# Splitting the attention probabilities and V into bf16 pairs

**Profile.** One profiled execution on the slowest core, in us unless ns is written; L12 is line 12 of the kernel. 1 busy time (PEld: TensorE's weight loads), 2 busy tenths in 40 slices (PEclk: granted clock), 3 DMA queues, 4 the chain that ended last, 5 costly groups with the idle time before them and its releaser, 6 DMA issues. The chain is left out here.

```text
span 7370.6 us, 63623 instructions; the slowest of 8 cores (7317.6 to 7370.6 us)
## 1 busy us (share of the span) xinstructions
PE 4949.3 (67%) x21894; PEld 2383.3 (32%) x21894; DVE 2298.1 (31%) x2917; ACT 1501.4 (20%) x2439; POOL 368.2 (5%) x620
## 2 busy tenths in 40 slices
PE   1666329997898856685777773588888853226677
PEld 1222114443343334332334331244434422112222
DVE  4100260001111123103332204555545546663310
ACT  4455420000000012002222200222222223310000
POOL 0111000000111100000000000000000000000000
PEclk9877659998999977787888886799999975558899
DMA  7899612111111121212111121433333249625555
GB/s 231 282 305 304 218 58 62 55 49 45 40 35 39 40 64 54 62 59 82 44 52 39 42 83 60 166 129 129 130 128 129 100 147 283 169 79 130 138 130 130
DMA packets 665415, 832.71 MB, mean 113 GB/s; under 512 B 434960, under 2 KB 518032, under 8 KB 608144
## 3 DMA queue, kind: packets, MB, share of 16 engines
q1 hardware_dynamic: 468368, 501.45, 22.8%
q0 software_dynamic: 49792, 268.47, 10.8%
q10 hardware_dynamic: 146944, 58.73, 2.9%
HBM read 702.66 MB, written 125.83 MB: 112 GB/s over the span
## 5 line engine op out<-in xcount | busy, mean ns | idle before, releaser
L1193 PE MATMUL PS_SC<-AF 128*128 128x512 bf16 x2048 | 805.2, 393 | 61.2 <-PEq L1123 61.2
L1199 PE MATMUL PS_SC<-AF 128*128 128x512 bf16 x2048 | 802.9, 392 | 0.0
L841 PE MATMUL PS_C<-AF 128*128 128x512 f32 (+3 forms) x768 | 414.3, 630 | 344.5 <-ACT AF L912 341.7
L595 PE MATMUL PS_D<-AF 128*128 128x512 bf16 x2304 | 539.3, 397 | 149.8 <-ACT AF L615 149.8
L595 PE MATMUL PS_C<-AF 128*128 128x512 bf16 x2304 | 534.8, 394 | 100.7 <-ACT AF L615 69.6
L1551 PE MATMUL PS_SC<-AF 128*128 128x512 bf16 x2048 | 514.5, 403 | 87.1 <-DMA AF<-TOUT 52.5
L690 PE MATMUL PS_C<-AF 128*128 128x512 bf16 x1536 | 343.5, 384 | 143.1 <-DVE AF L665 143.1
L178 ACT ACTIVATE AF<-AF 128x2048 f32<-128x2048 f32 x192 | 366.4, 1909 | 292.2 <-DMA AF<-wgv 189.7
L595 PEld LDWEIGHTS PS_D<-AF 128*128 128x128 bf16 x2304 | 232.6, 101 | 451.1 <-issue 202.4
L560 DVE CAST AF<-AF 128x2048 bf16<-128x2048 f32 x32 | 39.3, 1228 | 1055.1 <-PE PS_D L595 1012.1
L808 PE MATMUL PS_SC<-AF 128*128 128x512 f32 (+1 forms) x640 | 312.3, 624 | 78.4 <-DMA AF<-Qscr 54.3
(11 more groups left out here) (157 smaller groups left out, 5514.2 us busy)
## 6 DMA issues: line engine op xcount, KB each, us to landing
AF<-wgv POOLq DMA_DIRECT2D x128, 1024.0 KB, 9.1
AF<-wgv SPq DMA_DIRECT2D x128, 1024.0 KB, 5.0
AF<-wout POOLq DMA_DIRECT2D x64, 1024.0 KB, 8.1
AF<-wout SPq DMA_DIRECT2D x64, 1024.0 KB, 7.2
AF<-TOUT SPq DMA_DIRECT2D x512, 128.0 KB, 2.8
AF<-wo SPq DMA_DIRECT2D x128, 256.0 KB, 6.6
HMID<-AF POOLq DMA_DIRECT2D x128, 256.0 KB, 2.7
TOUT<-AF ACTq DMA_DIRECT2D x128, 256.0 KB, 6.1
```

The lines of the kernel that those rows point to most:

```text
L595: _pe_last = te.matmul(ps, self.bap(2 * wb[h % 2] + c * 128, [[1, 128]]), self.bap(2 * xb + c * ncols + grp * 512, [[1, 512]]), start=(c = ...
L841: te.matmul(self.PS_C.ap()[:, qlo * 128:512], self.af(VB0 + (h % 3) * 2048 + kt * 128, 128), self.af(PTB0 + (kt % 2) * 512 + qlo * 128, 51 ...
L1193: te.matmul(psv, self.bap(2 * AQ1T + c * 1024 + qt * 128, [[1, 128]]), self.bap(2 * (TT0 + mp * 8192) + c * 512, [[1, 512]]), start=(c == ...
L1199: _l = te.matmul(psg, self.bap(2 * AQ1T + c * 1024 + qt * 128, [[1, 128]]), self.bap(2 * (TT0 + mp * 8192 + 4096) + c * 512, [[1, 512]]), ...
```

**Timings so far.**

| what | value |
| --- | --- |
| time, median of 2 runs | 7773.38 us (7669.93 to 7876.83) |
| the profiled execution's own time | 7372.19 us |
| span of its slowest core | 7370.6 us |
| span of the 8 cores | 7317.6 to 7370.6 us |
| PE, DVE, ACT, POOL busy | 67%, 31%, 20%, 5% |
| DMA engines, mean share busy in 2900 to 3300 us | 20% |
| P·V matmuls (L841), busy in all | 414.3 us |
| PE idle before them, ended by ACT's copy (L912) | 341.7 us |
| granted clock, 2020 to 2560 us (V projection) | 0.92 |
| granted clock, 3300 to 3700 us (attention, s = 1) | 0.80 |

**Reference program.**

```python
Q = split_heads(Xn @ Wq + bq)
K = split_heads(Xn @ Wk + bk)
V = split_heads(Xn @ Wv + bv)
scores = jnp.einsum('bhqd,bhkd->bhqk', Q, K) / jnp.sqrt(jnp.float32(D_HEAD))
scores = jnp.where(causal, scores, jnp.float32(-jnp.inf))
A = jax.nn.softmax(scores, axis=-1)
AV = jnp.einsum('bhqk,bhkd->bhqd', A, V)
return AV.swapaxes(-2, -3).reshape(X.shape[:-1] + (D_MODEL,)) @ Wo + bo
```

**Change tried.** V is stored as two bf16 tensors, the rounded value and the rest. DVE does this in three operations per tile (addition, rounding, subtraction), in an order in which the addition of one tile lies between the other two of the tile before it. The probabilities are split in the same way: the exponential goes to a buffer PX of three slots, and DVE writes the high part Ph and the rest Pm. Both are transposed in bf16, copied together, and P·V is three bf16 matmuls. The scale of the scores goes into Q, so that one small DVE operation per score block is gone. DVE's list for a head is put in a new order.

```diff
+                    ev_op(0)                  # PSUM + bias, waits for PE's tile tk
+                    for tk in range(1, 16):
+                        evh_op(tk - 1)        # high part
+                        ev_op(tk)
+                        evm_op(tk - 1)        # rest; then_inc(DV): PE and the store wait for it
+                    evh_op(15)
+                    v.wait_ge(self.sems["VH"], mk["eh", 15])
+                    evm_op(15)
...
-                    for qt in range(4):
-                        dv_prog.append(("bias", h, qt))
-                        dv_prog.append(("norm", h, qt))
+                    for kind, qt in [("bTT", 0), ("bRed", 0),
+                                     ("bTT", 1), ("bRed", 1), ("rcp", 0),
+                                     ("bTT", 2), ("bRed", 2), ("rcp", 1),
+                                     ("Ph", 0),
+                                     ("bTT", 3), ("bRed", 3), ("rcp", 2),
+                                     ("Ph", 1), ("Pm", 0),
+                                     ("rcp", 3), ("Ph", 2), ("Pm", 1),
+                                     ("Ph", 3), ("Pm", 2), ("Pm", 3)]:
+                        dv_prog.append((kind, h, qt))
...
                             if kt == 0:
-                                te.wait_ge(self.sems["DV"], DVn[("norm", h, 3)])
+                                te.wait_ge(self.sems["DV"], DVn[("Pm", h, 3)])
...
                                 _l = te.transpose(
-                                    ps[:, qt * 128:(qt + 1) * 128],
-                                    self.af(PB0 + (h % 2) * 8192 + qt * 2048
-                                            + kt * 128, 128),
-                                    self.C_id.ap())
+                                    psb[:, qt * 128:(qt + 1) * 128],
+                                    self.bap(base + kt * 128, [[1, 128]]),
+                                    self.C_idb.ap())
+                                _l = te.transpose(
+                                    psb[:, 512 + qt * 128:512 + (qt + 1) * 128],
+                                    self.bap(base + 2048 + kt * 128, [[1, 128]]),
+                                    self.C_idb.ap())
...
+                            te.matmul(self.PS_C.ap()[:, qlo * 128:512], vh, pth,
+                                      start=(kt == 0), stop=False)
+                            te.matmul(self.PS_C.ap()[:, qlo * 128:512], vh, ptm,
+                                      start=False, stop=False)
+                            te.matmul(self.PS_C.ap()[:, qlo * 128:512], vm, pth,
+                                      start=False, stop=(kt == nkt - 1)
...
-                            v.tensor_scalar(self.TMP.ap()[:, 5:6],
-                                            self.TMP.ap()[:, 4:5],
-                                            ISQ, None, ALU.mult,
-                                            ALU.bypass).then_inc(self.inc("DV", 1), 1)
...
-                            sc.wait_ge(self.sems["DV"], DVn[("bias", h, qt)])
-                            sc.activation(self.af(PB0 + (h % 2) * 8192 + qt * 2048, rng),
+                            sc.wait_ge(self.sems["DV"], DVn[("bRed", h, qt)])
+                            war = (h, 0) if qt == 3 else (h - 1, 3 if qt == 0 else qt)
+                            if ("Pm",) + war in DVn:
+                                sc.wait_ge(self.sems["DV"], DVn[("Pm",) + war])
+                            sc.activation(self.af(PX + (qt % 3) * 2048, rng),
                                           self.PS_SC.ap()[:, 0:rng], ACT.Exp,
...
-                            sc.copy(self.af(PTB0 + (kt % 2) * 512 + qlo * 128,
-                                            512 - qlo * 128),
-                                    ps[:, qlo * 128:512]
-                                    ).then_inc(self.inc("AC", 1), 1)
+                            psrc = bass.AP(pst, qlo * 64,
+                                           [[512, 128], [256, 2], [1, ncl // 2]]
+                                           ).bitcast(BF16)
+                            sc.copy(self.bap(2 * (PTB0 + (kt % 2) * 512)
+                                             + qlo * 128, [[512, 2], [1, ncl]]),
+                                    psrc).then_inc(self.inc("AC", 1), 1)
```

More of the change, by code:

```diff
@@ L60, in __init__ @@
         self.Kscr = dram("Kscr", [H, DH, S], kind=skind)
-        self.Vscr = dram("Vscr", [H, S, DH], kind=skind)
+        self.VscrH = dram("VscrH", [H, S, DH], BF16, kind=skind)
+        self.VscrM = dram("VscrM", [H, S, DH], BF16, kind=skind)
         self.Qscr = dram("Qscr", [H, DH, T], kind=skind)
@@ L71, in __init__ @@
         self.C_bq = fx("C_bq", H)
+        self.C_bqs = fx("C_bqs", H)
         self.C_bk = fx("C_bk", H)
@@ L96, in __init__ @@
         self.PARTS = fx("PARTS", 392)
+        self.EVHt = nc.alloc_sbuf_tensor("EVHt", [128, 1024], BF16)
+        self.EVMt = nc.alloc_sbuf_tensor("EVMt", [128, 1024], BF16)
         self.PS_SC = nc.alloc_psum_tensor("PS_SC", [128, 2048], F32)
@@ L384, in _ @@
             def _(v):
+                if is_q:
+                    v.tensor_scalar(self.C_bqs.ap(), self.C_bq.ap(), ISQ, None,
+                                    ALU.mult, ALU.bypass)
                 m = {}
@@ L536, in p2_proj @@
         wsrc = self.wq if is_q else self.wk
-        bias = self.C_bq if is_q else self.C_bk
+        bias = self.C_bqs if is_q else self.C_bk
+        evsc = ISQ if is_q else 1.0
         dst_scr = self.Qscr if is_q else self.Kscr
@@ L615, in _ @@
                         sc.activation(ev, ps, ACT.Identity, bias=bias.ap()[:, h:h + 1],
-                                      scale=1.0).then_inc(self.inc("AE", 1), 1)
+                                      scale=evsc).then_inc(self.inc("AE", 1), 1)
                         sc.wait_ge(self.sems["AE"], self.cnt["AE"])
@@ L668, in _, with ev_op @@
                             ALU.add, ALU.subtract).then_inc(self.inc("DV", 1), 1)
-                    for tk in range(16):
+                    mk = {}
+                    def ev_op(tk):
                         idx = oc * 16 + tk
@@ L672, in _, with evh_op, evm_op @@
                         sp = f"G{idx % 2}"
-                        v.wait_ge(self.sems[sp], c0[sp] + 64 * (idx // 2))
+                        v.wait_ge(self.sems[sp], c0[sp] + 128 * (idx // 2))
                         ps = (self.PS_C if idx % 2 == 0 else self.PS_D).ap()
-                        ev = self.af(EV2 + (idx % 2) * 512, 512)
-                        v.tensor_tensor(ev, ps, self.af(OF_BV + oc * 512, 512),
-                                        ALU.add).then_inc(self.inc("DV", 1), 1)
+                        mk["ev", tk] = self.vmark(v.tensor_tensor(
+                            self.af(EV2 + (idx % 2) * 512, 512), ps,
+                            self.af(OF_BV + oc * 512, 512), ALU.add))
+                    def evh_op(tk):
+                        v.wait_ge(self.sems["VH"], mk["ev", tk])
+                        mk["eh", tk] = self.vmark(v.tensor_copy(
+                            self.EVHt.ap()[:, (tk % 2) * 512:(tk % 2) * 512 + 512],
+                            self.af(EV2 + (tk % 2) * 512, 512)))
+                    def evm_op(tk):
+                        v.wait_ge(self.sems["VH"], mk["eh", tk])
+                        v.scalar_tensor_tensor(
+                            self.EVMt.ap()[:, (tk % 2) * 512:(tk % 2) * 512 + 512],
+                            self.af(EV2 + (tk % 2) * 512, 512), 0.0,
+                            self.EVHt.ap()[:, (tk % 2) * 512:(tk % 2) * 512 + 512],
+                            ALU.add, ALU.subtract).then_inc(self.inc("DV", 1), 1)
+                    ev_op(0)
[6 more added lines that the diff above has]
+                    evm_op(15)
             @blk.tensor
@@ L707, in _ @@
                             h = oc * 4 + j
-                            self.dma(gp, self.Vscr.ap()[h, tk * 128:(tk + 1) * 128, :],
-                                     ev[:, j * 128:(j + 1) * 128], sp)
+                            self.dma(gp,
+                                     self.VscrH.ap()[h, tk * 128:(tk + 1) * 128, :],
+                                     self.EVHt.ap()[:, (idx % 2) * 512 + j * 128:
+                                                    (idx % 2) * 512 + (j + 1) * 128],
+                                     sp)
+                            self.dma(gp,
+                                     self.VscrM.ap()[h, tk * 128:(tk + 1) * 128, :],
+                                     self.EVMt.ap()[:, (idx % 2) * 512 + j * 128:
+                                                    (idx % 2) * 512 + (j + 1) * 128],
+                                     sp)
     def p3_attn(self):
@@ L714, in p3_attn @@
         KB0, VB0, QB0, PTB0, MASKS = 24576, 28672, 34816, 35840, 36864
+        PX = 38912
         X1B, WOB, X0B = 0, 8192, 24576
@@ L785, in _ @@
                             sy.wait_ge(self.sems["PE"], PEn[("PV", h - 3, nkt - 1)])
```

(109 more changed lines are left out.)

**Estimate beforehand.** Where the change acts no engine was taken to be full; PE waits for a chain of others. The terms 90 + 133 + 62 - 50 + 30 gave +265 us, so 8040 us, with a range of 7780 to 8200 us.

**After the run.** Run time went up by 4.3%.

The changed kernel is slower: 7985.82 us, median of 11 runs (7698.86 to 8168.30), against 7589.69 us for the kernel before in the same comparison (10 runs, 7377.26 to 7876.83). The ratio is 1.0434 with a 95% interval of 1.0413 to 1.0455, about 320 us. A die time is the median span of a die's four cores, and for a kernel the median over the dies within 1% of its fastest one: 7345 us before, 7684 us after.

The account below looks back on a forecast made before the run.

Parts of the forecast that it names:

- The projection of V: V tiles: PE sits out one addition and one subtraction after each, 1.6 us on 14 tiles of 4 column blocks, +90 us.
- The fourth exponential: Attention, second half: it waits about 2.6 us for a reciprocal, high part and low part before its shared buffer is free.
- The passes left after the last exponential: Turn between heads, second half: five passes, 8.7 us with the reciprocal, before the next transposes, which came after 3.0 us.
- The two attention stages: Both halves: +133 us in the second, +62 us in the first, 50 us taken off, +30 us for the clock.
- the give-back: P·V and score blocks: bf16 saves about 104 us, a dropped DVE operation some 30; doubled copy eats most, leaving 50 us.
- The clock: PE: longer gaps mean more time at the lower clock, +30 us, an estimate.
- The strongest other way: Whole kernel: passes and tile wait hidden, matmul gain and dropped operation counted in full, 7640 us; chance of faster 0.07.

**Why the prediction was right.**

The forecast was slower by 265 us, at 8040 us with a range of 7780 to 8200 us; measured were 7985.82 us and a ratio of 1.0434, which is about 320 us. The main cause is where DVE's new passes stand in its list, ahead of what PE and ACT wait for. With the V tiles and the attention passes put in another order, and no work taken away, the kernel took 7459 us instead of 7684 us (7345 us before): 225 of 339 us. These are die times, the median span of a die's four cores, as are the gains of whole kernels below; stages and waits are those of core 5.

- The projection of V was to lose 90 us, because the signal for a tile had moved behind the addition of the next one. PE waited 56 times 1.61 us for it, 90.4 us, where 1.6 us were forecast. The whole stage lost 119 us, some 30 us more, of which 12 us are a longer wait for the weights at the start of the column blocks (103.5 to 115.7 us) and 8 us more PE busy time (671.6 to 679.7 us). With the three operations put one after another the stage took 805 us instead of 914 us (795 us before).
- The fourth exponential was to wait 2.6 us more for the buffer that it shares with the first block. PE's wait behind it went from 4.99 us to 7.56 us. With that one pass moved ahead the kernel took 52 us less.
- The passes left after the last exponential were to put off the next head's transposes from 3.0 to 8.7 us. They came 8.9 us after it, and PE's wait for DVE there rose from 16.5 to 169.9 us in all. With the passes spread over the head, which moves the pass of the step above as well, it fell to 92.6 us and the kernel took 137 us less.
- The two attention stages were to lose 175 us net; they lost 55 and 149 us, 204 us. Of this the two waits just named were forecast nearly right, 195 us in all: the one at the turn grew by 153 us, and the buffer added some 47 us to the one before P·V.
- The step that was mis-sized is, as far as the waits show, the give-back, 50 us. It set the saving of three bf16 products against a copy that doubles, and took part of the saving as left. The product did get cheaper: at the higher clock a key block of full width took 0.65 us instead of 0.86 us, the quarter that was forecast. But the copy went from 0.589 to 1.015 us for the full width. PE's wait before P·V rose by 90 us, from 341.8 to 432.3 us: with the shared buffer freed earlier it was 385.2 us, and in the kernel with both orders mended and only half of the copy made (the low part of the probabilities left out of the product) 344.9 us, so that some 47 us of it are the buffer's and 40 us the copy's. PE's busy time in attention fell by only 34 us, from 836.2 to 802.5 us, at a lower clock. With the 40 us of the copy that is a loss of 6 us, where the give-back and the clock together were to be a gain of 20 us. Halving the copy was worth 101 us of the whole kernel, 75 us by the two halves of attention. So the product's saving went to the copy and the clock.
- The clock was to cost 30 us, an estimate. The granted clock fell from 0.76 to 0.73 in the first half and from 0.83 to 0.74 in the second. In the trace after, at one turn between heads, PE's bf16 transposes follow each other in 0.055 us before the 7.56 us of idle time and in 0.11 us behind it, the pace of 2.4 and of 1.2 GHz. The Trainium skill, "TensorE: Matmul & The Clock Gate", section "What's actually happening", says that an idle array is held at the lower level and that activity releases it; the trace agrees. Two kernels with the passes spread show the link: with half the copy PE waited 40 us less for it and the same PE instructions were busy for 44 us less; with most of the fourth block's low part left out PE waited 47 us less at the turn and was busy for 16 us less. In the second half the clock rose from 0.76 to 0.79 and 0.80. No run took the clock's part by itself, so its price is not known apart from the waits.
- The absolute time, 54 us from the forecast, was near partly by luck: the forecast started from two runs of before, 7669.93 and 7876.83 us, both 270 us or more above that kernel's four fastest (7377 to 7398 us), and the median of the changed kernel lies 270 us or more above its own four fastest (7699 to 7716 us).
- The strongest other way, 7640 us, had the passes and the tile wait hidden under other work. None of the three new waits, for the tile, the buffer and the turn, was hidden.

**What to carry to other kernels.**

Before splitting an operand into two bf16 parts, follow the list of the engine that makes the parts. A signal that moves behind an operation which itself waits for PE's next tile undoes the double buffer: PE then sits out what follows, here an addition and a subtraction, 1.61 us on 56 tiles, however idle the engine is on average (DVE was busy 31% of the span before). Put a pass as early as its data allows, so that what is left after the last producer is as short as it can be; the same work in another order was worth 225 us here. Count the copy between two matmuls with the matmuls: P·V got a quarter cheaper at the same clock, but its operand got twice as many elements to copy, and that copy lay on the path.

**What was not expected of the hardware.**

Less work on PE made it busy for hardly less time. In attention the product went from float32 to three bf16 matmuls, yet PE was busy for 802.5 us against 836.2 us, while the waits grew and the clock fell from 0.83 to 0.74 in the second half. With the passes spread PE was busy for 805.1 us at 0.73 and 0.76; with half the copy as well, the same number of PE instructions took 761.3 us at 0.78 and 0.79. A wait taken away from PE can pay twice: halving the copy removed 40 us of that wait and 44 us of busy time, and the two halves lost 75 us.

Two bf16 transposes cost PE as much as the one float32 transpose that they replace. The timelines, before and then after, show the transposes and the product of one key block at the higher clock:

```profile
3706.68 0.60 PE L826 MATMUL PS_B<-C_id,AF 128*128 128x128 f32 x4
...
3707.12 1.02 PE L841 MATMUL PS_C<-AF 128*128 128x512 f32 x2
...
3707.98 0.60 PE L826 MATMUL PS_A<-C_id,AF 128*128 128x128 f32 x4
```

```profile
3974.26 0.22 PE L878 MATMUL PS_B<-C_idb,AF 128*128 128x128 bf16 x1
...
3974.65 0.22 PE L882 MATMUL PS_B<-C_idb,AF 128*128 128x128 bf16 x1
...
3974.71 0.38 PE L905 MATMUL PS_C<-AF 128*128 128x512 bf16 x1
...
3975.36 0.22 PE L878 MATMUL PS_A<-C_idb,AF 128*128 128x128 bf16 x1
```

Four float32 blocks took 0.60 us; eight bf16 ones started within 0.39 us of each other, 0.055 us apart, the last one 0.22 us long, 0.61 us in all. The product behind them went from 0.86 us (3707.12 to 3707.98) to 0.65 us (3974.71 to 3975.36).
